# Placing a head group's rows by on-chip DMA copies instead of by selection matmuls and ScalarE copies

### What is the reference?

```python
# a quarter of the work: one batch element's expert encoder (self attention)
qkv = x @ iw.T + ib
q, k, v = jnp.split(qkv, 3, axis=-1)
q, k, v = (rs(q), rs(k), rs(v))            # (heads 16, tokens 512, 8)
scores = jnp.einsum('bhqd,bhkd->bhqk', q, k) / scale
attn = jax.nn.softmax(scores, axis=-1)
o = jnp.einsum('bhqk,bhkd->bhqd', attn, v)
# cross attentions: the same with 154 keys from a context, and masks
# linear attention: q, k = relu(.) + eps; causal sums, no softmax
```

### Which lines change?

The selection matmuls, their matrices and the PSUM banks that they held are gone, and so are ScalarE's copies to `q_st` and `k_dense`. SyncE instead issues six DMA copies for each head group, 24 for each attention, from one place in SBUF to another: three of 32 key rows to `k_dense` (for expert 1, to `k_dense_1` in the first half of `hid`) and three of 32 query rows to `q_st`, each row up to 1 KB. Each group has its own semaphore, `moved[G]`. The masked copies stay: ScalarE makes them for cross and expert attentions, now from `k_dense` in SBUF in float16 instead of from PSUM in float32, and VectorE for the linear ones. The places of the masked copies in the plan move, expert 0 has none of them beside its groups any more, and the table of turns is new for every engine. The expert's second part of weights is loaded after its first moves. Two loads of the selection matrices at the start are gone, and the token-major and feature-major inputs get a semaphore each. Some semaphores of the feature attention are merged with the same order kept, and one ScalarE exponential of four elements is put at the start of stream 0.

```diff
--- before.py
+++ after.py
@@ -90,10 +90,9 @@
                        "state_out": 0 if self.has_max else 1}
 
 
-        self.value_tile = None
-        self.late = {2 * G + i: (G - 2, 7 + 2 * i) for G in (2, 3) for i in range(2)} if kind == "self" else {}
+        self.value_tile, self.late = None, {}
         if kind == "self" and name != "expert 0":
-            self.late = {4: (0, 5), 5: (0, 8), 6: (0, 11), 7: (0, 14)}
+            self.late = {2: (0, 3), 3: (0, 6)}
             self.value_tile = 2
         self.order = [(self, what, n) for _, what, n in self.holders()]
 
...
@@ -109,15 +108,26 @@
-    def place_select(self, i):
+    def place_mask(self, G):
 
 
         if not self.has_max:
-            return at(f"{self.name} select", 0.2 + 0.1 * i)
-        return at(f"{self.name} select", 0.4 + 0.3 * i) if i < 2 else at(f"{self.name} max", 0.1 * i - 0.15)
-
-    def select_beside(self, G, tile):
+            return at(f"{self.name} select", 0.4 + 0.15 * G)
+        return at(f"{self.name} max", 0.2 * G - 0.15) if G else at(f"{self.name} select", 0.7)
+
+    def place_move(self, G):
+
+
+        if self.late:
+            return (at(f"{self.name} select", 0.3), at(f"{self.name} select", 0.6), at("expert 0 group 3"), at("expert 1 group 0"))[G]
+        return at(f"{self.name} select", 0.3 + 0.1 * G)
+
+    def mask_beside(self, G, tile):
         return [i for i, beside in self.late.items() if beside == (G, tile)]
+
...
@@ -271,46 +282,43 @@
 
 ORDER_OF = {
     "sync": (
-        "012122223322111111"
+        "0165444477112211227744443146111111112211"
     ),
     "gpsimd": (
-        "1222222222111122223111132222222211112211112222"
+        "122222222211112222411422222222111122223113"
     ),
     "tensor": (
...
@@ -387,8 +395,8 @@
         self.kp = self.hid
 
 
-        self.k_dense = self.pt[:, 1, 0:2, :].rearrange("p a b -> p (a b)").bitcast(F16)\
-            .rearrange("p (g k) -> p g k", g=NG)
+        dense = lambda a: a.rearrange("p a b -> p (a b)").bitcast(F16).rearrange("p (g k) -> p g k", g=NG)
+        self.k_dense, self.k_dense_1 = dense(self.pt[:, 1, 0:2, :]), dense(self.hid[:, 0:2, :])
         self.intra = self.pt[:, 0, :, :]
         self.k_tok = self.pt[:, 1, 2, :]
         self.state = self.pt[:, 1, 3, 0:(NT - 1) * P].rearrange("p (j g c) -> p j g c", j=NT - 1, g=GH)
...
@@ -617,8 +622,25 @@
+                def moves(w, a):
+
+
+                    k_rows = w.k_dense_1 if a.expert else w.k_dense
+                    for G in range(NG):
+                        yield a.place_move(G)
+                        if G == 0:
+                            sp.wait_ge(w.split, a.past("split") + 2)
+                        if a.expert:
+                            sp.wait_ge(w.scored, a.past("scored") - (NG - 1 - G) * a.tiles)
+                        src = slice(32 * G, 32 * G + 32)
+                        for part, k_part in enumerate((w.k_hi, w.k_lo, w.k_hi)):
+                            sp.dma_start(k_rows[32 * part:32 * part + 32, G, 0:a.nk], k_part[src, 0:a.nk]).then_inc(w.moved[G], 16)
+                        for part, q_part in enumerate((w.q_hi, w.q_hi, w.q_lo)):
+                            sp.dma_start(w.q_st[32 * part:32 * part + 32, G, :], q_part[src, :]).then_inc(w.moved[G], 16)
+
                 def stream(n, w):
                     def batch(it):
+                        lin, cross0, cross1, *experts = attentions_of(w, it)
                         one = lambda a: of_batch(a, it, n)
                         yield at("store") - PERIOD if it else -LAG * n
                         if it:
...
@@ -635,11 +657,13 @@
                         ew, er = [[t[name][bass.ds(e, 1)].squeeze(0) for e in expert] for name in ("ew", "er")]
-                        first = attentions_of(w, it)[3]
+                        first = experts[0]
...
@@ -648,9 +672,12 @@
                                 sp.wait_ge(w.v_ready, first.past("v_ready") + 1)
                             sp.dma_start(w.ein[:, :], ew[s][:, 0:EIN]).then_inc(w.e_in, 16)
                             sp.dma_start(w.ebv[:, :], er[s][0:1, :].partition_broadcast(P)).then_inc(w.e_in, 16)
+                            yield from moves(w, experts[s])
                             if s:
                                 yield at("mlp 0", 1.0)
                                 sp.wait_ge(w.e_y2, NT * (TOPK * it + s))
+                            else:
+                                yield at("expert 0 select", 0.7)
                             sp.dma_start(w.ew[:, :], ew[s][:, EIN:EIN + EWN]).then_inc(w.e_rest, 16)
                             if s:
                                 yield at("norm y 0", 1.0)
...
@@ -813,23 +840,12 @@
                                 last = mm(out[:, kt * D:(kt + 1) * D], w.x_T[:, kt * P:(kt + 1) * P], a.wv, start=True, stop=True)
                         last.then_inc(w.projected, 1)
 
-                    def select_rows(i):
-
-                        G, keys = i // 2, i % 2 == 0
-                        if i < 2:
-                            if a.name == "lin" and a.round == 0 and keys:
-                                pe.wait_ge(load_b, 16 * 6)
-                            pe.wait_ge(w.split, a.past("split") + i + 1)
-                        n, hi, lo, sel = (a.nk, w.k_hi, w.k_lo, select) if keys else (S, w.q_hi, w.q_lo, select_q)
-                        out = bank[take_bank("select", i)][0:ST, 0:n]
-                        mm(out, sel[:, 0, G, :], hi[:, 0:n], start=True, stop=False)
-                        mm(out, sel[:, 1, G, :], lo[:, 0:n], start=False, stop=True).then_inc(w.selected, 1)
-
                     def max_step(n):
 
                         G, i = divmod(n, a.msteps)
                         if i == 0:
-                            pe.wait_ge(w.stacked, a.past("stacked") + 2 * G + 2)
+                            pe.wait_ge(w.moved[G], a.moves() + 16 * 6)
+                            pe.wait_ge(w.stacked, a.past("stacked") + G + 1)
                         out = bank[take_bank("max", n)]
                         if a.self_keys:
                             qt, g = i // GH, i % GH
...
@@ -1284,19 +1297,15 @@
                     if a.expert is not None:
                         act.wait_ge(w.e_bias, a.nth + 1)
                     actv(w.q_full, w.bank[q_bank], ACT.Identity, bias=a.bq, scale=a.scale).then_inc(w.biased, 1)
-                    def stack_rows(i):
-                        G, keys = i // 2, i % 2 == 0
-                        act.wait_ge(w.selected, a.past("selected") + i + 1)
-                        if keys and a.kind == "causal":
-
-                            copy(w.k_dense[0:ST, G, :], w.bank[a.bank_of("select", i)][0:ST, :]).then_inc(w.stacked, 1)
-                            return
-                        if not keys:
-                            copy(w.q_st[0:ST, G, :], w.bank[a.bank_of("select", i)][0:ST, :]).then_inc(w.stacked, 1)
-                            return
+                    def mask_keys(G):
+
+
+                        act.wait_ge(w.moved[G], a.moves() + 16 * 6)
+                        if a.expert:
+                            act.wait_ge(w.scored, a.past("scored") - (NG - 1 - G) * a.tiles)
+                        k_rows = w.k_dense_1 if a.expert else w.k_dense
                         for g in range(GH):
-
-                            last = actv(w.k_st[0:ST, G, g, 0:a.nk], w.bank[a.bank_of("select", i)][0:ST, 0:a.nk], ACT.Identity,
+                            last = actv(w.k_st[0:ST, G, g, 0:a.nk], k_rows[0:ST, G, 0:a.nk], ACT.Identity,
                                         scale=colmask[0:ST, g:g + 1])
                         last.then_inc(w.stacked, 1)
 
...
@@ -1314,18 +1323,18 @@
                             act.wait_ge(w.o_turned, a.past("o_turned") + G - 1)
                         copy(w.o_sb[:, G % 2, :], w.bank[3]).then_inc(w.o_out, 1)
 
-                    for i in range(2 * NG):
-                        if i not in a.late:
-                            yield a.place_select(i)
-                            stack_rows(i)
-                        if a.kind == "causal" and i == 2:
-                            yield a.place_select(i)
-                            take(w, a.round, w.k_tok, w.bank[a.bank_of("keys", 0)], "keys lin")
+                    if a.kind == "causal":
+                        yield at(f"{a.name} select", 0.4)
+                        take(w, a.round, w.k_tok, w.bank[a.bank_of("keys", 0)], "keys lin")
+                    for G in range(NG if a.has_max else 0):
+                        if G not in a.late:
+                            yield a.place_mask(G)
+                            mask_keys(G)
                     for G in range(NG):
                         for tile in range(a.tiles):
-                            for i in a.select_beside(G, tile):
+                            for i in a.mask_beside(G, tile):
                                 yield at(f"{a.name} group {G}", tile / a.tiles)
```

(57 more changed lines are left out.)

99 lines of the change are left out of this document (49 added, 50 removed).

### What does the profiler show before the change?

How to read it: one execution, slowest core, us unless ns; L and a number is a source line. 1 busy time by engine, 2 the same in 40 slices (tenths; PEclk the granted TensorE clock), 3 DMA queues, 4 the chain that set the end, 5 groups by cost and what they waited for, 6 DMA issues and landing times.

```text
span 1372.8 us, 19401 instructions
## 1 busy us (share of the span) xinstructions
PE 1208.9 (88%) x7198; PEld 569.4 (41%) x7198; DVE 928.3 (68%) x2421; ACT 719.3 (52%) x1357; POOL 85.6 (6%) x85
## 2 busy tenths in 40 slices
PE   5988899889879999999679898998996899999995
PEld 2653356554322223442346434554543233244333
DVE  6777642476478778784578765345754988786936
ACT  2236443335348787757322653432554588777571
POOL 1010000000000000100210001000001000000102
PEclk9899999889879999999889999998898899999997
DMA  8000000000110000010010000000002000000100
GB/s 210 1 1 1 1 1 0 1 1 1 37 52 1 1 1 1 1 47 12 16 38 2 1 1 1 0 1 0 1 1 81 8 1 1 1 0 2 58 1 16
DMA packets 16086, 20.75 MB, mean 15 GB/s; under 512 B 4154, under 2 KB 11966, under 8 KB 15978
## 3 DMA queue, kind: packets, MB, share of 16 engines
q1 hardware_dynamic: 15993, 19.53, 5.0%
HBM read 18.45 MB, written 1.05 MB: 14 GB/s over the span
## 4 chain that ended last, share of the span: by engine, by line
PE 61%; DVE 23%; ACT 9%; issue 4%; POOL 1%; DMA 1%; SPq 0%; POOLq 0%; DVEq 0%; ACTq 0%
PE psum L939 10%; DVE neg_max L1510 7%; PE psum L874 7%; PE psum L836 5%; ACT k_st L1299 3%; ACT pt L1309 3%; PE psum L948 2%; PE psum L842 2%; PE psum L825 2%; PE psum L746 2%; DVE neg_max L1514 2%; PE psum L917 2%; PE psum L1039 2%; DVE stats L1608 2%; PE psum L826 1%
## 5 line engine op out<-in xcount | busy, mean ns | idle before, releaser
L1309 ACT ACTIVATE pt<-psum 128x512 f32<-128x512 f32 x672 | 370.3, 606 | 173.7 <-PE psum L874 126.2
L1510 DVE TENSOR_REDUCE neg_max<-psum 128x1 f32<-128x512 f32 x512 | 325.8, 684 | 70.4 <-PE psum L836 68.0
L874 PE MATMUL psum<-q_st,k_st 104*128 104x512 f16 (+1 forms) x640 | 226.4, 389 | 14.0 <-DVE neg_max L1510 7.9
L939 PE MATMUL psum<-pt,v 128*32 128x512 f32 (+1 forms) x1536 | 204.1, 611 | 0.1
L836 PE MATMUL psum<-k_st,q_st 96*128 96x512 f16 x512 | 184.5, 397 | 20.0 <-DVE neg_max L1510 8.1
L1514 DVE TENSOR_REDUCE neg_max<-psum 128x2 f32<-128x320 f32 x256 | 114.5, 485 | 41.1 <-PE psum L845 23.6
L1299 ACT ACTIVATE k_st<-psum,colmask 96x160 f16<-96x160 f32 (+1 forms) x256 | 116.4, 537 | 42.8 <-PE psum L826 42.6
L874 PEld LDWEIGHTS psum<-q_st,k_st 104*128 104x128 f16 (+1 forms) x640 | 60.8, 98 | 133.2 <-DVE neg_max L1510 46.8
L687 POOL TENSOR_TENSOR rstd<-var,half 128x4 f32<-128x4 f32 x44 | 44.7, 1016 | 1114.9 <-DVE var L1600 1114.9
L836 PEld LDWEIGHTS psum<-k_st,q_st 96*128 96x128 f16 x512 | 48.6, 99 | 131.8 <-issue 32.3
L1315 ACT COPY o_sb<-psum 128x512 f32<-128x512 f32 x80 | 47.1, 589 | 96.7 <-PE psum L917 58.7
(11 more groups left out here) (241 smaller groups left out, 1752.4 us busy)
## 6 DMA issues: line engine op xcount, KB each, us to landing
ew<-in_ew SPq DMA_DIRECT2D x8, 578.0 KB, 4.2
er<-in_er SPq DMA_DIRECT2D x8, 384.0 KB, 4.6
ein<-in_ew SPq DMA_DIRECT2D x8, 193.0 KB, 2.4
x_T<-in_x_T SPq DMA_DIRECT2D x4, 256.0 KB, 2.9
x<-in_x SPq DMA_DIRECT2D x4, 256.0 KB, 3.3
out<-x SPq DMA_DIRECT2D x4, 256.0 KB, 2.4
pt<-in_wq_t SPq DMA_DIRECT2D x1, 512.0 KB, 4.3
pt<-in_wk_t SPq DMA_DIRECT2D x1, 512.0 KB, 5.2
```

Of the source, the lines that this page charges most:

```text
L874: last = mm(out, w.k_st[0:K, G, g, kt * P:(kt + 1) * P], w.q_st[0:K, G, :], start=True, stop=a.kind != "cross_full")
L939: last = mm(w.p[32 * g:32 * g + 32, 3, :], w.v[k0:k1, kt, c:c + 32], w.pt[k0:k1, u % 2, 0 if rest else g, :], start=kt == 0, stop=kt == a. ...
L1309: actv(w.pt[:, u % 2, g, :], bank, ACT.Exp).then_inc(w.weighted, 1)
L1510: V.tensor_reduce(w.neg_max[:, G, qt, g:g + 1], w.bank[a.bank_of("max", n)][:, 0:a.nk], AX.X, ALU.max, negate=True).then_inc(w.reduced, 1)
```

### How long did it take before?

| | before |
|---|---|
| time, median of 3 runs | 1378.57 us |
| time of the profiled execution | 1374.98 us |
| its span | 1372.8 us |
| PE busy | 1208.9 us (88%) |
| PE weight load busy | 569.4 us (41%) |
| DVE busy | 928.3 us (68%) |
| ACT busy | 719.3 us (52%) |
| second selection matmul of each pair (line 826), PE busy, all | 59.5 us |
| masked key copies (line 1299), ACT busy | 116.4 us |
| mean DMA rate | 15 GB/s |
| granted PE clock | 0.936 |
| PE busy from 400 to 500 us, from 1100 to 1200 us | 90.2 us, 94.4 us |

### What was expected?

It took the kernel as mostly bound by TensorE's work, with VectorE binding in the row maxima. Its terms, 51 + 25 - 12 = 64 us less, were cut to 58 for VectorE, giving 1320 us, range 1280 to 1372.

### Did it help?

Change in run time: +4.8%.

The change made the kernel slower: 1444.16 us (median of 4 runs, 1438.38 to 1448.23) against 1377.75 us of the kernel before, a ratio of 1.0485 with a 95% interval of 1.0444 to 1.0526. The profiled execution has a span of 1443.4 us against 1372.8 us, so 70.6 us more.

A forecast was written before the change was run, and what follows sets the result against it.

The forecast's parts named there:

- The cost of the copies: Start of each of ten attentions per stream: first group waits 2.7 us more, 27 us, over half hidden, leaving 12 us.
- One issue: On SyncE's queue: each added copy takes about 0.47 us to issue, 24 per attention, 480 in all, some 228 us.
- The landing: First group of an attention: a landing of about 1.7 us after six issues of 2.8 us.
- The gain on TensorE: Removed selection matmuls: TensorE loses about 120 us of work in 320 matmuls, about 41 us of it on the chain.
- the discount for work off the chain: Removed TensorE work off the chain pays only in part: 20 to 30 us of the remaining 80.
- The other side: SyncE's single in-order queue starts every attention some 5 us late, TensorE idles, near 1400 us; chance of slower 0.12.

### Why was the prediction wrong?

**Main cause.** The prediction was 1320 us, faster; the kernel took 1444 us, 66 us more than the kernel before. The main cause is the time that SyncE needs to issue 24 small copies for each attention, one after the other and for both streams in one queue. With the same bytes moved by two copies for each head group in place of six (that kernel leaves out the right choice of rows), the kernel took 1383.0 us, 3.6 us above the kernel before, so 63 of the 66 us are gone. In the kernel after, SyncE's queue holds 15% of the chain of waits, and ScalarE waits 106.4 us for the copies; with two copies per group it holds 0%, and ScalarE waits 19.1 us. That even then nothing is gained from the removed matmuls has a second cause: TensorE runs at half clock for more of the time, which the prediction had no term for.

**The cost of the copies: the step that failed.** The prediction charged 2.7 us to each attention, for the first group alone, let the other stream's work hide more than half of it, and ended at 12 us. The first group by itself was priced about right: 4.5 us from its first issue to its landing, and 119.6 to 124.5 us, 5.0 us, were measured where a cross attention starts. But the issues of the later groups were left out of the sum, though the total of them stood in the text ("some 228 us on a queue that is otherwise nearly idle"; 480 issues at 0.47 us are 226 us, and at the measured 0.635 us they are 305 us). An idle queue says how much fits into it, and not how long its user waits: the masked copies of consecutive groups started 3.8 us apart, in the rhythm of six issues. And when both streams start an attention together, 48 issues stand in one line, from 119.6 to 149.9 us. In place of 12 us TensorE's idle time grew by 69 us, of which 48 are gone with two copies per group.

**One issue.** It was taken as 0.47 us, from loads from HBM. The copies from SBUF to SBUF took 0.59 us each, one every 0.635 us, 15.2 us for an attention and not 11. The kernel before had four issues of the same kind, of the key bias, with a median of 0.54 us; that row was the better witness. The landing was right: 1.7 us taken, 1.8 us measured. The page "DMA: Bandwidth & Descriptors" of the Trainium skill, in its section "Issuing engines are not separate DMA queues", says that starting DMAs from several engines saves only the sequencer's time to start them, which it calls usually small beside the DMA. Here it was not small: 3.8 us of issues for a group against 1.8 us for the landing. Sending part of the copies from another engine was not tried.

**The gain on TensorE: right in size, by two errors.** The prediction took 120 us of matmuls away, by their recorded durations of 0.38 to 0.42 us (0.24 us for those of 160 columns), and then counted 41 us of it on the chain and 25 us of the rest, 66 us in all. But durations of matmuls overlap. This is the timeline of TensorE in the kernel before, four selection matmuls in a row:

```profile
21.23 0.38 PE L825 MATMUL psum<-hid,select_q 128*96 128x512 f16 x1
21.44 0.38 PE L826 MATMUL psum<-hid,select_q 128*96 128x512 f16 x1
21.66 0.38 PE L825 MATMUL psum<-hid,select 128*96 128x512 f16 x1
21.87 0.38 PE L826 MATMUL psum<-hid,select 128*96 128x512 f16 x1
```

They start 0.21 to 0.22 us apart. 256 of them with 512 columns are 55 us, and the 64 with 160 columns, scaled by columns, are 4 us, so some 60 us and not 120. TensorE's busy time without the loss to the clock fell by 71 us. So the work was taken as twice its size, and the discount for work off the chain, a guess, brought the term back to where the rows put it; that is luck. By the Trainium skill, page "TensorE: Matmul & The Clock Gate", Part 1, matmuls of 512 columns at 2.4 GHz start 215.7 ns apart; the trace agrees with its 0.21 to 0.22 us.

**The clock: left out.** The prediction had no term for it. In windows of 5 us TensorE was at half clock for 343 us after against 163 us before, and lost an estimated 140 us to it against 67 us. These 73 us, and not a wait, are why TensorE was busy as long as before with 320 matmuls fewer. With two copies per group 23 of the 73 us are gone and 50 us stay. That the half clock is a cost beyond the waits was shown by adding work in the kernel with two copies per group: there the clock was at 1.00 at 50 us, TensorE waited for about 2 us between 53 and 56 us, and from 57 us on it was at 0.50, although TensorE was busy all the time from 60 to 110 us. A burst of 24 unneeded 512-column matmuls in the place of these waits kept the clock at 1.00, 146 matmuls went by in the ten microseconds where 78 had, and the time fell from 1.0028 to 0.9926 of the kernel before, some 14 us. In the kernel after, the same burst gave 9 us (1435.0 us), where the intervals overlap; there the clock had risen before the burst began, which it had not in the trace of the kernel after, so the 9 us are not shown to be the burst's.

**The other side.** The rival that the prediction named, SyncE's one in-order queue holding each attention back by some 5 us, was the right mechanism for the waits, without the clock. Its time of 1400 us was 44 us too low, and its chance of 12% far too small for a price that nothing in the text had bounded.

**What stays open.** Issuing the very first copies ahead of the loads at the start (from 12.8 us instead of 29.6 us) gave 1438.7 us, no clear difference. With two copies per group and the burst the kernel is at 0.9926 of the kernel before, some 10 us faster, where 60 to 71 us of TensorE's work are gone; 23 us more of idle time and 31 us more of clock loss than before are left in that trace. How much of this is the first group's remaining wait of 2.7 us and how much the new turn tables was not separated. Nor is it shown why TensorE stayed at half clock while it was busy all the time from 70 to 115 us. The selection matmuls, which are gone, are not needed for a rise: in the kernel before the clock was at 0.50 from 34 to 43 us and at 1.00 from 44 us on, and no selection matmul ran between 26 and 51 us. From 44 to 75 us TensorE hardly waited there (busy over 99% of the time), and the clock stayed up; whether the missing waits or the selection matmuls of that stretch kept it up was not tested.

### What carries over to other kernels?

Before moving work to a DMA queue, count its issues and lay them end to end for everyone who shares the queue: a consumer waits for all issues ahead of its last copy and then for that copy's landing (here six issues, 3.8 us, for every further group), however idle the queue is on average. Cost removed matmuls by their distance from start to start and not by their duration, and ask what a new wait on TensorE does to its clock, since the matmuls behind the wait can pay for it too (from 57 to 110 us here, behind 2 us of waits). Neither six copies of 32 KB nor two of 384 KB were best for the first consumer here (5.0 and 4.7 us, against 2.7 us with two of 96 KB): what counts is issue time plus landing of just what it needs.

### What did the runs show of the hardware?

- An issue of a copy from SBUF to SBUF took SyncE 0.59 us, one of the first loads from HBM 0.43 us; three in a row of the former took 1.86 us. The size hardly mattered: 32 KB and 96 KB both took 0.59 us, 384 KB 0.61 to 0.67 us.
- Landing from SBUF to SBUF, in copies of rows of up to 1 KB: 1.8 us for 32 KB, 2.1 us for 96 KB, 4.1 us for 384 KB.
- TensorE, 100% busy with the small matmuls of a linear attention, stayed at 1.2 GHz for over 40 us. In a kernel with fewer copies it fell from 2.4 to 1.2 GHz behind 2 us of waits; with a burst of 24 matmuls of 512 columns in their place it stayed at 2.4 GHz for the same work. Adding these matmuls made the kernel faster, by some 14 us.
- Masked copies on ScalarE did not gain from a source in SBUF in float16: 96x160 took 0.42 us against 0.39 us from PSUM in float32, and four in a row 1.38 us against 1.23 us.
